# Gated cross attention and feed-forward on one core: the first three tiles' masks cut in two, the last unit's parts stacked, the skip term's sum split into two fp32r products

## The chip, the cores and the metric

One core of one Trainium2 chip (trn2) runs the whole program. The metric is the device time of an execution in microseconds, and the number given for a kernel is the median of its runs. Nothing is timed but the device program: numpy lays the inputs out before it.

## The reference

All sizes are fixed: B = 16 batches, D = 128 rows, L = 256 columns, 8 heads, so 16 groups of 8 rows. The kernel handles one group of all batches at a time: a tile of 16 x 8 = 128 rows by 256 columns, 16 tiles.

```python
def _L0_xattn_ref(v, k, bias, x1, x2, num_heads):
    kv = vr[:, :, :, None, :] * x2r[:, :, None, :, :]
    y = irfft(rfft(kv, n=2*L) * rfft(k, n=2*L), n=2*L)[..., :L]      # causal convolution with k
    y = y + kv * skip                                                # skip: one number per row of D
    out = jnp.einsum('bhijl,bhil->bhjl', y, x1r)

def _L0_ffn_ref(x, gate_w, up_w, down_w, gate_s, up_s, down_s):
    g = (xf @ gate_w.T) * gate_s          # INTER = 704
    u = (xf @ up_w.T) * up_s
    return ((silu(g) * u) @ down_w.T) * down_s

x = x + tanh(g_xattn) * _L0_xattn_ref(layernorm(x), k, fside, ctx, ctx, 8)
x = x + tanh(g_ffn)   * _L0_ffn_ref(layernorm(x), ...)
```

`gate_w`, `up_w` and `down_w` hold only -1, 0 and 1.

## The kernel before

**Attention of a tile.** v is the normalised x, c the context. A convolution is a product with a Toeplitz matrix, so the kernel forms, for each batch, the scores v^T c over the 8 rows of a head group, multiplies them by the Toeplitz matrix T (the mask), and multiplies the result by c again. `scores` (L954 to L967) makes the scores of a tile in three waves of four PSUM banks (`g_ps`), from `v_stk` and `c_stk`, in which high part and low part of the fp32 numbers are stacked on partitions so that one fp32r product gives nearly fp32. DMAs that SyncE issues fill the stacks (`stack_c`, `stack_v`, L255 to L282). VectorE multiplies three banks of a wave by T in one instruction (`mask_most`, L781). ScalarE copies the fourth out (`take_quarter`, L548) and GpSimd multiplies it (`mask_quarter`, L388). `mix` (L971 to L991) multiplies the masked scores by c (`cT_wide`) in fp32, and writes `out_ps`; its first part stands between the first and the second wave of the next tile, its second part between the second and the third.

**Skip term.** GpSimd forms `vbc` = v x bias x c (`skip_terms`, L371). `sum_skip` (L1006 to L1017) sums it over the rows of a head group by one fp32 product with the matrix `same_b` of ones and zeros. `skip_product` (VectorE, L796) multiplies by c and tanh(g), `add_skip` (GpSimd, L379) adds x into `xs`, and `residual1` (VectorE, L807) adds the attention: x1. In an even step `sum_skip` stands behind the first scores, in an odd step behind the second part of `mix`, directly ahead of the third scores.

**Feed-forward.** It works on pairs of tiles. After the second layernorm (`statistics2`, `center2`, `normalize2`) TensorE turns the tile (`turn_x`, L1002), ScalarE and VectorE split it into high and low fp32r parts (`xT_high` L573, `xT_low` L815), and `unit` forms 128 columns of gate and up (units 0 to 4) or 64 of each (unit 5, the last, REST = 64 columns), each by three fp32r products: high x high, low x high, high x low (`split_product`, L944 to L947). ScalarE applies silu (L583), VectorE multiplies by up (`times_up`, L822), ScalarE and GpSimd split the result (`h_high` L604, `h_low` L394), and `down` (L1042 to L1059) sums six units for each tile of the pair, again by three products (one fp32 product each in the first pair, L1057). The down weights are first multiplied by down_s x tanh(g) on GpSimd (`scale_down`, L400), so their low part is not zero; ScalarE and VectorE split them (`down_high` L599, `down_low` L835). `residual2` (L830) adds x1 to the sum in PSUM, and the result is stored.

**Order.** Every engine's order is written out by hand: tiles 0 to 3 one by one, then a loop over steps k = 4 to 19. In step k tile k is masked, tile k - 1 mixed. An odd step starts the pair (k - 3, k - 2) with units 0 to 3 and finishes the pair (k - 5, k - 4); an even step forms units 4 and 5 of the pair (k - 4, k - 3) and nearly all of its down products. One even and one odd step make a period. Statistics and splitting of tile k + 2's inputs (`statistics1`, `center1`, `normalize1`, `v_high`, `v_low`, `c_high`, `c_low`, `inverse_std1`) are spread between. Each engine works through its list in order, so a wait holds up all that stands behind it.

**Lead-in.** For tile 0 VectorE normalises (`early_normalize1`, L771), ScalarE rounds, GpSimd subtracts, and SyncE issues all six copies into the stacks. Ahead of the first scores TensorE multiplies the unit matrix 16 times (`keep_warm`, L1064).

## Time and profile before

| | us |
|---|---|
| median of 3 runs | 222.63 |
| lowest, highest | 222.28, 226.95 |
| the profiled execution, its own time | 222.93 |
| its span in the trace | 221.0 |
| TensorE busy | 201.1 |
| VectorE busy | 166.9 |
| ScalarE busy | 134.3 |
| GpSimd busy | 163.4 |

The span is what the trace covers, from the first to the last record; 1.93 us of the execution's own time lie around it. Busy times are those of one core over the span. A mean granted clock of 0.961 of TensorE's full speed stands beside them.

### The profile page before, as it was taken

To read this page: it belongs to the slowest core of one execution; us is meant where nothing else is said; L and a number is where in the kernel's file an instruction comes from. 1 tells how busy PE (TensorE), PEld (TensorE's weight loads), DVE (VectorE), ACT (ScalarE), POOL (GpSimd) and SP (SyncE) were. 2 spreads that over 40 slices of the span, in tenths; PEclk is the share of its full clock that TensorE was granted. 3 is DMA by queue.
4 is the path that set the end of the run, shared out by engine and by line. 5 is a ranking of instruction groups with operands and counts; after the bars stand their busy time and mean duration, and the time that the engine had idled before them with its cause. 6 is when DMAs were issued, how large, how long until landed. Compare 5 with 4: busy or idle time off the path is not lost.

```text
span 221.0 us, 6425 instructions
## 1 busy us (share of the span) xinstructions
PE 201.1 (91%) x2438; PEld 161.9 (73%) x2438; DVE 166.9 (76%) x307; ACT 134.3 (61%) x292; POOL 163.4 (74%) x202
## 2 busy tenths in 40 slices
PE   7556776979999999999999999999999999998994
PEld 7433443676968788696969697878878796978983
DVE  6886898899978878878788777977987778734231
ACT  3567565658665875668664967387648644454350
POOL 7786797997967799769986897789796965633240
PEclk9955899799999999999999999999999999999999
DMA  5879839153526051705262243511240101000101
GB/s 135 290 224 351 263 116 342 38 191 98 165 92 199 28 184 57 260 5 169 71 201 86 81 159 112 180 64 59 84 134 8 66 3 49 3 0 3 47 0 47
DMA packets 22213, 25.77 MB, mean 117 GB/s; under 512 B 2664, under 2 KB 18088, under 8 KB 22056
## 3 DMA queue, kind: packets, MB, share of 16 engines
q1 hardware_dynamic: 21616, 24.85, 34.3%
q10 hardware_dynamic: 568, 0.53, 0.7%
q8 instruction: 19, 0.31, 0.6%
q14 instruction: 10, 0.08, 0.1%
HBM read 10.69 MB, written 2.10 MB: 58 GB/s over the span
## 4 chain that ended last, share of the span: by engine, by line
PE 81%; DVE 13%; issue 1%; ACT 1%; DMA 1%; SPq 1%; POOL 0%; DVEq 0%; POOLq 0%
PE out_ps L989 20%; PE unit_ps L945 15%; PE unit_ps L947 13%; PE unit_ps L946 13%; PE g_ps L966 11%; DVE A L781 7%; PE out_ps L1016 4%; PE turn_ps L1002 3%; PE unit_ps L1057 2%; DVE h L822 1%; DMA v_stk<-v_sp 1%; ACT gate L583 1%; DVE wgu_lo L841 1%; DVE of_head L848 1%; SPq L280 1%
## 5 line engine op out<-in xcount | busy, mean ns | idle before, releaser
L781 DVE TENSOR_TENSOR A<-g_ps,ins 128x1536 f32<-128x1536 f32 x48 | 84.3, 1757 | 16.9 <-PE g_ps L966 16.0
L388 POOL TENSOR_TENSOR A<-Gs,ins 128x512 f32<-128x512 f32 x48 | 62.9, 1310 | 17.0 <-ACT Gs L548 16.8
L945 PE MATMUL unit_ps<-xT_hi,wgu_hi 128*128 128x256 f32 x176 | 52.1, 296 | 2.1 <-DVE wgu_lo L841 1.1
L989 PE MATMUL out_ps<-A,cT_wide 128*32 128x128 f32 (+1 forms) x1024 | 50.4, 339 | 0.0
L946 PE MATMUL unit_ps<-xT_lo,wgu_hi 128*128 128x256 f32 x176 | 49.3, 280 | 0.0
L947 PE MATMUL unit_ps<-xT_hi,wgu_lo 128*128 128x256 f32 x176 | 49.3, 280 | 0.0
L394 POOL TENSOR_TENSOR h_lo<-h,h_hi 128x256 fp32r<-128x256 f32 x42 | 30.9, 739 | 23.0 <-ACT h_hi L604 23.0
L548 ACT ACTIVATE Gs<-g_ps 128x512 f32<-128x512 f32 x48 | 28.5, 593 | 21.1 <-PE g_ps L966 20.0
L989 PEld LDWEIGHTS out_ps<-A,cT_wide 128*32 128x32 f32 x1024 | 28.8, 112 | 15.2 <-issue 4.5
L966 PE MATMUL g_ps<-c_stk,v_stk 32*128 32x128 f32 (+1 forms) x512 | 28.8, 322 | 11.8 <-DVE A L781 9.1
L966 PEld LDWEIGHTS g_ps<-c_stk,v_stk 32*128 32x128 f32 x512 | 19.6, 197 | 24.5 <-DVE A L781 11.4
L822 DVE SCALAR_TENSOR_TENSOR h<-unit_ps,scal,gate 128x256 f32<-128x256 f32 (+1 forms) x48 | 23.2, 482 | 18.6 <-ACT gate L583 18.3
L945 PEld LDWEIGHTS unit_ps<-xT_hi,wgu_hi 128*128 128x128 f32 x176 | 33.1, 188 | 4.1 <-DVE wgu_lo L841 1.3
L583 ACT ACTIVATE gate<-unit_ps,scal 128x256 f32<-128x256 f32 (+1 forms) x48 | 22.6, 472 | 19.3 <-PE unit_ps L947 18.6
L946 PEld LDWEIGHTS unit_ps<-xT_lo,wgu_hi 128*128 128x128 f32 x176 | 33.2, 188 | 0.0
L947 PEld LDWEIGHTS unit_ps<-xT_hi,wgu_lo 128*128 128x128 f32 x176 | 33.1, 188 | 0.0
L945 PE MATMUL unit_ps<-wd_hi,h_hi 128*128 128x256 f32 x84 | 24.5, 292 | 1.1 <-DVE h L822 1.1
L947 PE MATMUL unit_ps<-wd_hi,h_lo 128*128 128x256 f32 x84 | 23.7, 282 | 0.0
L946 PE MATMUL unit_ps<-wd_lo,h_hi 128*128 128x256 f32 x84 | 23.7, 282 | 0.0
L604 ACT ACTIVATE h_hi<-h 128x256 fp32r<-128x256 f32 x42 | 17.4, 413 | 9.8 <-DVE h L822 9.7
L362 POOL TENSOR_TENSOR v_sp<-v,v_sp 128x256 fp32r<-128x256 f32 x16 | 12.2, 765 | 7.7 <-ACT v_sp L511 7.7
L945 PEld LDWEIGHTS unit_ps<-wd_hi,h_hi 128*128 128x128 f32 x84 | 15.9, 189 | 2.4 <-DVE h L822 1.7
(70 smaller groups left out, 295.0 us busy)
## 6 DMA issues: line engine op xcount, KB each, us to landing
ins<-packed SPq DMA_DIRECT2D x29, 256.0 KB, 3.6
c_stk<-c_sp SPq DMA_DIRECT2D x48, 128.0 KB, 2.3
v_stk<-v_sp SPq DMA_DIRECT2D x48, 128.0 KB, 2.1
out<-res SPq DMA_DIRECT2D x16, 128.0 KB, 2.8
wgu<-gate_up SPq DMA_DIRECT2D x1, 1408.0 KB, 7.1
wd<-down SPq DMA_DIRECT2D x1, 640.0 KB, 4.8
...
```

Source lines behind the costliest of these rows:

```text
L388: nc.gpsimd.tensor_tensor(by_batch(A[:, a_slot(h, w), RG - 1, :], w), by_batch(Gs[:, w, :], w), T(h, w).unsqueeze(1).broadcast_to([P, n, B ...
L394: nc.gpsimd.tensor_tensor(h_lo[:, u, :], h_all[:, u, :], h_hi[:, u, :].bitcast(F32), ALU.subtract).then_inc(h_lo_ready, 1)
L548: nc.scalar.activation(Gs[:, w, :], g_ps[:, RG - 1, :], ACT.Copy).then_inc(quarter_out, 1)
L583: nc.scalar.activation(gate[lo:P, u % 2, :], unit_ps[0:rows, u % 2, 0:TOK], ACT.Silu, scale=scal[0:rows, GS + u:GS + u + 1]).then_inc(silu ...
L604: nc.scalar.activation(h_hi[:, u, :], h_all[:, u, :], ACT.Copy).then_inc(h_hi_ready, 1)
L781: nc.vector.tensor_tensor(by_batch(A[:, a_slot(h, w), 0:RG - 1, :].rearrange("p r n -> p (r n)"), w), by_batch(g_ps[:, 0:RG - 1, :].rearra ...
L822: nc.vector.scalar_tensor_tensor(out=h_all[lo:P, u, :], in0=unit_ps[lo:P, u % 2, at:at + TOK], scalar=scal[lo:P, US + u:US + u + 1], in1=g ...
L945: nc.tensor.matmul(dest, w_hi, a_hi, start=first, stop=False)
L946: nc.tensor.matmul(dest, w_hi, a_lo, start=False, stop=False)
L947: return nc.tensor.matmul(dest, w_lo, a_hi, start=False, stop=last)
L966: last = nc.tensor.matmul(g_ps[:, rg, n * width:(n + 1) * width], v_stk[rows, h % DEEP, bq, m], c_stk[rows, h % DEEP, bq, l], start=True, ...
L989: last = nc.tensor.matmul(out_ps[rg * QUAD:(rg + 1) * QUAD, mb * P:L], w_at, A[:, a_slot(h, w), rg, n * width:(n + 1) * width], start=((mb ...
```

## The change

*Sum of the skip term.* For tiles 4 to 15 ScalarE rounds `vbc` to fp32r (`skip_high`), GpSimd subtracts (`skip_low`), and TensorE multiplies `same_b` by the two parts. For an odd tile both parts are made in its own step, for an even tile at the end of the step before.

*Stacked last unit.* Unit 5 has 64 columns. Its high part stays on partitions 64 to 127 of `h_hi`, its low part is put on partitions 0 to 63 by VectorE (`rest_low`), and the down weights of the unit are loaded into both halves. Two products take the place of three.

*Scale of the down product.* The down weights stay as they are (only -1, 0, 1). VectorE multiplies the sum by down_s x tanh(g) (`scale_result`, 16 instructions) and adds x1 later (`residual2`, now out of SBUF). `scale_down` goes, and `down_low` moves to GpSimd.

*Lead-in.* In tiles 0 to 2 scores and masks come in two parts: the two outer row groups, of which VectorE masks one bank and GpSimd the other, then the two inner ones. `keep_warm` products stand between. Tile 0's normalising, rounding and subtraction are shared out anew, two of its copies are issued from ScalarE's queue, memsets move, and the loads come in another order. `xs` goes: `add_skip` writes into `skip`. x1 gets a fifth slot.

```diff
-XSLOTS = 4
+XSLOTS = 5
+FINE = 3
...
+def is_fine(h):
+    return h < FINE
...
+def has_split_sum(h):
+    return EARLY < h < H
...
-                        if C_PART[s] == part:
+                        if C_PART[s] == part and (h, s) != (0, STACK - 1):
...
-                        if V_PART[s] == part:
+                        if V_PART[s] == part and (h, s) != (0, 1):
...
+            def skip_low(h):
+                if not has_split_sum(h):
+                    return
+                pool.wait_ge(vbc_hi_ready, split_sums(h))
+                nc.gpsimd.tensor_tensor(vbc_lo[:, :], vbc[:, h % 2, :], vbc_hi[:, :].bitcast(F32), ALU.subtract
+                                        ).then_inc(vbc_lo_ready, 1)
...
-            def scale_down(u):
...
+            def down_low(n):
+                pool.wait_ge(wd_hi_ready, n + 1)
+                nc.gpsimd.tensor_tensor(wd_lo[:, 2 * n:2 * n + 2, :], wd[:, 2 * n:2 * n + 2, :],
...
                     c_low(upcoming(k))
+                    if k > EARLY + 1:
+                        skip_low(k)
                 mask_quarter(k, 1)
...
+                if k in (4, 5):
+                    down_low(0 if k == 4 else 2)
                 mask_quarter(k, 2)
+                if k == 4:
+                    down_low(1)
+                if b is None:
+                    skip_low(k + 1)
...
-                if has_split_down(b):
-                    h_low(b, 5)
...
+            def first_v_high():
+                act.wait_ge(centered1, 1)
+                act.wait_ge(rstd1_ready, 1)
+                nc.scalar.activation(v_sp[:, 0, 0, :], v[:, 0, :], ACT.Copy, scale=rstd[:, 0, 0:1]
+                                     ).then_inc(v_hi_ready, 1)
...
+            def skip_high(h):
+                if not has_split_sum(h):
+                    return
+                act.wait_ge(vbc_ready, h + 1)
+                act.wait_ge(skip_done, h)
+                nc.scalar.activation(vbc_hi[:, :], vbc[:, h % 2, :], ACT.Copy).then_inc(vbc_hi_ready, 1)
...
                     take_quarter(k, 0)
+                    skip_high(k)
                     c_high(upcoming(k))
...
                     take_quarter(k, 2)
+                    skip_high(k + 1)
                     if a is not None:
                         silu(a, 0)
...
+            def mask_outer(h, w):
+                dve.wait_ge(outer_done, waves(h, w))
...
+                nc.vector.tensor_tensor(by_batch(A[:, a_slot(h, w), 0, :], w), by_batch(g_ps[:, 0, :], w),
...
+            def mask_inner(h, w):
+                dve.wait_ge(g_done, waves(h, w))
...
-            def residual2(pair, s):
+            def scale_result(pair, s):
                 dve.wait_ge(down_done, pair + s + 1)
...
+                nc.vector.tensor_tensor(res[:, s, :], unit_ps[:, s, 0:L], wd_s[:, :], ALU.mult).then_inc(res_scaled, 1)
+
+            def residual2(pair, s):
+                dve.wait_ge(res_scaled, pair + s + 1)
+                nc.vector.tensor_tensor(res[:, s, :], res[:, s, :], x1[:, (pair + s) % XSLOTS, :], ALU.add
                                         ).then_inc(res_ready, 1)
...
+            def rest_low(pair):
+                dve.wait_ge(h_hi_ready, units(pair - 2, NU))
+                lo = P - REST
+                nc.vector.tensor_tensor(h_hi[0:REST, FULL, :], h_all[lo:P, FULL, :], h_hi[lo:P, FULL, :].bitcast(F32),
+                                        ALU.subtract).then_inc(rest_low_ready, 1)
...
                     mask_most(k, 2)
+                    if has_split_down(b):
+                        rest_low(b)
                     statistics2(k - 1)
...
                     if r is not None:
-                        residual2(r, 0)
-                        residual2(r, 1)
+                        scale_result(r, 0)
+                        scale_result(r, 1)
                     mask_most(k, 1)
...
                     skip_product(k)
-                    statistics1(upcoming(k))
+                    if r is not None:
+                        residual2(r, 0)
+                        residual2(r, 1)
                     if a is not None:
                         times_up(a, 1)
-                    if k == 5:
-                        down_low(1)
+                    statistics1(upcoming(k))
                     statistics2(k - 1)
...
                 if waves(h, w) > 1:
+                    pe.wait_ge(quarter_out, waves(h, w) - 1)
+                if is_fine(h):
+                    if waves(h, w) > 1:
+                        pe.wait_ge(outer_masked, waves(h, w) - 1)
+                    blocks(h, w, (0, RG - 1)).then_inc(outer_done, 1)
+                    keep_warm(between)
+                if waves(h, w) > 1:
                     pe.wait_ge(most_masked, waves(h, w) - 1)
...
+                blocks(h, w, (1, 2) if is_fine(h) else range(RG)).then_inc(g_done, 1)
...
                 pe.wait_ge(vbc_ready, h + 1)
+                if has_split_sum(h):
+                    pe.wait_ge(vbc_lo_ready, split_sums(h))
...
+                if has_split_sum(h):
+                    nc.tensor.matmul(out_ps[:, L:2 * L], same_b[:, :], vbc_hi[:, :], start=True, stop=False)
+                    last = nc.tensor.matmul(out_ps[:, L:2 * L], same_b[:, :], vbc_lo[:, :], start=False, stop=True)
...
-                    if has_split_down(pair):
+                    if has_split_down(pair) and u == FULL:
+                        nc.tensor.matmul(unit_ps[:, s, 0:L], h_hi[:, u, sl], wd_hi[:, u, :], start=False, stop=False)
+                        last = nc.tensor.matmul(unit_ps[:, s, 0:L], h_hi[:, u, sl], wd_lo[:, u, :], start=False,
+                                                stop=True)
```

The new instructions' places, engine by engine. First VectorE in an odd step of the loop, from the pass over the down product on (`res<-unit_ps`); before:

```order
L830 TENSOR_TENSOR res<-unit_ps,x 128x256 x2
L781 TENSOR_TENSOR A<-g_ps,ins 128x1536
L815 TENSOR_TENSOR xT_lo<-turn_ps,xT_hi 128x2x128
L807 SCALAR_TENSOR_TENSOR x<-out_ps,tanh_g,xs 128x256
L781 TENSOR_TENSOR A<-g_ps,ins 128x1536
L822 SCALAR_TENSOR_TENSOR h<-unit_ps,scal,gate 128x256
L796 SCALAR_TENSOR_TENSOR skip<-out_ps,tanh_g,ins 128x256
L745 BN_STATS stats<-ins 128x6
L747 BN_AGGR mv<-stats 128x2
L751 TENSOR_SCALAR neg_mean<-mv 128x1
L752 TENSOR_SCALAR var_eps<-mv 128x1
L822 SCALAR_TENSOR_TENSOR h<-unit_ps,scal,gate 128x256
```

The same stretch of VectorE's list now:

```order
L930 TENSOR_TENSOR res<-unit_ps,wd_s 128x256 x2
L879 TENSOR_TENSOR A<-g_ps,ins 128x1536
L913 TENSOR_TENSOR xT_lo<-turn_ps,xT_hi 128x2x128
L905 SCALAR_TENSOR_TENSOR x<-out_ps,tanh_g,skip 128x256
L879 TENSOR_TENSOR A<-g_ps,ins 128x1536
L920 SCALAR_TENSOR_TENSOR h<-unit_ps,scal,gate 128x256
L894 SCALAR_TENSOR_TENSOR skip<-out_ps,tanh_g,ins 128x256
L934 TENSOR_TENSOR res<-res,x 128x256 x2
L920 SCALAR_TENSOR_TENSOR h<-unit_ps,scal,gate 128x256
L812 BN_STATS stats<-ins 128x6
L814 BN_AGGR mv<-stats 128x2
L818 TENSOR_SCALAR neg_mean<-mv 128x1
```

Two additions (L934) and the second times_up (L920, h) now stand ahead of the statistics.

GpSimd in the same odd step and into its end; `A` is mask_quarter, `c_sp` c_low, `vbc` skip_terms, `v_sp` v_low; before:

```order
L388 TENSOR_TENSOR A<-Gs,ins 128x512
L355 TENSOR_TENSOR c_sp<-ins,c_sp 128x256
L388 TENSOR_TENSOR A<-Gs,ins 128x512
L371 TENSOR_TENSOR vbc<-vb,ins 128x256
L388 TENSOR_TENSOR A<-Gs,ins 128x512
L394 TENSOR_TENSOR h_lo<-h,h_hi 128x256
L341 TENSOR_TENSOR rstd<-var_eps,minus_half 128x1
L394 TENSOR_TENSOR h_lo<-h,h_hi 128x256
L362 TENSOR_TENSOR v_sp<-v,v_sp 128x256
```

GpSimd's list there now:

```order
L424 TENSOR_TENSOR A<-Gs,ins 128x512
L383 TENSOR_TENSOR c_sp<-ins,c_sp 128x256
L407 TENSOR_TENSOR vbc_lo<-vbc,vbc_hi 128x256
L424 TENSOR_TENSOR A<-Gs,ins 128x512
L401 TENSOR_TENSOR vbc<-vb,ins 128x256
L424 TENSOR_TENSOR A<-Gs,ins 128x512
L407 TENSOR_TENSOR vbc_lo<-vbc,vbc_hi 128x256
L430 TENSOR_TENSOR h_lo<-h,h_hi 128x256
L367 TENSOR_TENSOR rstd<-var_eps,minus_half 128x1
L430 TENSOR_TENSOR h_lo<-h,h_hi 128x256
L392 TENSOR_TENSOR v_sp<-v,v_sp 128x256
```

Two subtractions (L407) are new, the first for the odd tile itself, the second for the next even tile.

TensorE at the start of the program, from the first scores (`g_ps`) on; before:

```order
L966 MATMUL g_ps<-c_stk,v_stk 128x256 x16
L1016 MATMUL out_ps<-vbc,same_b 128x256
L966 MATMUL g_ps<-c_stk,v_stk 128x128 x16
L966 MATMUL g_ps<-c_stk,v_stk 128x256 x8
L989 MATMUL out_ps<-A,cT_wide 32x256 x12
```

TensorE's list there now, in which `unit_ps<-ident` is a warm-up product:

```order
L1207 MATMUL unit_ps<-ident 128x128 x6
L1091 MATMUL g_ps<-c_stk,v_stk 128x256 x8
L1207 MATMUL unit_ps<-ident 128x128 x2
L1091 MATMUL g_ps<-c_stk,v_stk 128x256 x4
L1207 MATMUL unit_ps<-ident 128x128 x3
L1091 MATMUL g_ps<-c_stk,v_stk 128x256 x4
L1146 MATMUL out_ps<-vbc,same_b 128x256
L1091 MATMUL g_ps<-c_stk,v_stk 128x128 x8
L1207 MATMUL unit_ps<-ident 128x128 x3
L1091 MATMUL g_ps<-c_stk,v_stk 128x128 x8
```

The scores of a wave come in two halves of 4 or 8 products, with warm-up products between them.

## Rows read from the trace of the kernel before

**Rows 1.** the page, busy us (share of the span) and instructions
```profile
PE 201.1 (91%) x2438; PEld 161.9 (73%) x2438; DVE 166.9 (76%) x307; ACT 134.3 (61%) x292; POOL 163.4 (74%) x202
```

**Rows 2.** busy us (instructions) by stage; clock, DMA share, GB/s
```profile
11.76:51.23 39.47, 29.20 (x381) 19.69 (x382) 33.21 (x53) 24.81 (x50) 32.17 (x36) 0.80 0.65 213
...
121.25:144.78 23.53, 23.53 (x303) 19.10 (x303) 19.16 (x37) 16.04 (x38) 19.62 (x25) 1.00 0.38 125
191.90:221.00 29.10, 24.07 (x236) 22.21 (x235) 8.94 (x24) 11.18 (x27) 9.77 (x14) 1.00 0.05 19
```

**Rows 3.** waits, whole span: who waited for whom, us, times, longest
```profile
PE g_ps L966 <- DVE A L781: 9.1, 6, 2.1
```

**Rows 4.** timeline, start of the work: start, length, engine, line, [idle before]
```profile
10.91 0.80 PE L966 MATMUL g_ps<-c_stk,v_stk 32*128 32x256 f32 x8 [2.65 <-DMA v_stk<-v_sp]
...
14.43 1.76 DVE L781 TENSOR_TENSOR A<-g_ps,ins 128x1536 f32<-128x1536 f32 x1 [0.91 <-PE g_ps L966]
...
51.23 1.76 DVE L781 TENSOR_TENSOR A<-g_ps,ins 128x1536 f32<-128x1536 f32 x1
```

**Rows 5.** groups of instructions by shape: busy us, mean ns, idle before
```profile
L781 DVE TENSOR_TENSOR A<-g_ps,ins 128x1536 f32<-128x1536 f32 x48 | 84.3, 1757 | 16.9 <-PE g_ps L966 16.0
L388 POOL TENSOR_TENSOR A<-Gs,ins 128x512 f32<-128x512 f32 x48 | 62.9, 1310 | 17.0 <-ACT Gs L548 16.8
...
L394 POOL TENSOR_TENSOR h_lo<-h,h_hi 128x256 fp32r<-128x256 f32 x42 | 30.9, 739 | 23.0 <-ACT h_hi L604 23.0
...
L815 DVE TENSOR_TENSOR xT_lo<-turn_ps,xT_hi 128x256 fp32r<-128x256 f32 x16 | 6.7, 416 | 1.2 <-ACT xT_hi L573 1.2
```

**Rows 6.** timeline, TensorE, around products of the sum
```profile
123.22 0.70 PE L1016 MATMUL out_ps<-vbc,same_b 128*128 128x256 f32 x2
123.84 0.42 PE L989 MATMUL out_ps<-A,cT_wide 128*32 128x256 f32 x4
...
134.47 0.39 PE L945 MATMUL unit_ps<-wd_hi,h_hi 128*128 128x256 f32 x1
134.70 0.28 PE L946 MATMUL unit_ps<-wd_lo,h_hi 128*128 128x256 f32 x1
134.82 0.28 PE L947 MATMUL unit_ps<-wd_hi,h_lo 128*128 128x256 f32 x1
...
139.07 0.70 PE L1016 MATMUL out_ps<-vbc,same_b 128*128 128x256 f32 x2
```

**Rows 7.** timeline, VectorE and ScalarE, first mask and end of a period
```profile
123.34 1.76 DVE L781 TENSOR_TENSOR A<-g_ps,ins 128x1536 f32<-128x1536 f32 x1 [0.89 <-PE g_ps L966]
...
144.12 0.14 DVE L752 TENSOR_SCALAR var_eps<-mv 128x1 f32<-128x1 f32 x1
144.18 0.47 DVE L822 SCALAR_TENSOR_TENSOR h<-unit_ps,scal,gate 128x256 f32<-128x256 f32 x1
...
144.30 0.51 ACT L494 ACTIVATE v<-ins,neg_mean 128x256 f32<-128x256 f32 x1 [0.41 <-DVE var_eps L752]
```

**Rows 8.** timeline, VectorE, the last two additions
```profile
217.34 0.78 DVE L830 TENSOR_TENSOR res<-unit_ps,x 128x256 f32<-128x256 f32 x2 [2.87 <-PE unit_ps L947]
```

**Rows 9.** timeline, ScalarE and GpSimd, from rstd to the odd tile's quarter
```profile
132.93 0.51 ACT L502 ACTIVATE v<-v,rstd 128x256 f32<-128x256 f32 x1 [0.90 <-POOL rstd L341]
...
135.30 0.51 ACT L564 ACTIVATE xn<-xn,rstd 128x256 f32<-128x256 f32 x1 [0.52 <-POOL rstd L348]
...
136.11 0.58 ACT L548 ACTIVATE Gs<-g_ps 128x512 f32<-128x512 f32 x1
...
136.77 1.29 POOL L388 TENSOR_TENSOR A<-Gs,ins 128x512 f32<-128x512 f32 x1 [0.86 <-ACT Gs L548]
```

**Rows 10.** timeline, VectorE and GpSimd, a collision
```profile
82.25 0.88 DVE L835 TENSOR_TENSOR wd_lo<-wd,wd_hi 128x512 fp32r<-128x512 f32 x1
...
82.63 1.65 POOL L388 TENSOR_TENSOR A<-Gs,ins 128x512 f32<-128x512 f32 x1
```

**Rows 11.** waits in the period 121.25 to 144.78
```profile
POOL h_lo L394 <- ACT h_hi L604: 1.4, 2, 1.1
```

400 lines of the change are left out of this document (237 added, 163 removed).

## The prediction

> **What bounds the kernel now.** The profiled execution took 222.93 us by its own time; its trace spans 221.0 us, and 1.93 us lie around it. The median of the three runs is 222.63, so the two agree within 0.15%. I work against 222.93.
>
> I read the busy times first, then the busy times by stage. TensorE is busy for 91% of the span, but that average hides two programs [rows 1]. From 121.25 to 144.78, one period of two tiles, TensorE is busy for all 23.53 us, VectorE for 19.16 and GpSimd for 19.62 [rows 2]. Such periods follow one another from tile 6 on. Ahead of them, from 11.76 to 51.23, TensorE works 29.20 of 39.47 us at a mean granted clock of 0.80, and VectorE 33.21: there VectorE is the bound, with 6.26 us of holes [rows 2]. The waits name the hole: VectorE and TensorE take turns, TensorE stands 9.1 us for the mask product, and VectorE waits 0.91 us for the scores ahead of the second mask [rows 3, 4]. At the end, 191.9 to 221.0, only TensorE's own chain is left.
>
> So each edit has to be priced by stage: in the lead-in by what it takes off VectorE's chain, in the periods by what it takes off TensorE, provided that nobody else is then late.
>
> **Lead-in (tiles 0 to 3).** The mask of a wave is cut into an outer part (one bank) and an inner one (two), and the scores likewise, so TensorE fills one part while VectorE masks the other. A whole mask takes 1757 ns for 1536 columns, a pass of 256 columns out of PSUM 416, so 1.05 ns for a column; by that the pieces take about 0.68 and 1.22 us, an estimate [rows 5]. The holes can close, at 0.15 us more work in each of nine waves. The start is earlier too: the last piece of v's stack waited for VectorE's normalising, ScalarE's rounding and GpSimd's subtraction, and SyncE's queue issued all three copies one after another. Two of these issues go to ScalarE's queue, the normalising goes into the rounding, and the subtraction to VectorE. I put the first scores at 9.7 instead of 10.91 and the first mask at 10.1 instead of 11.76 (ScalarE's and VectorE's work for tile 1 stands ahead of it) [rows 4]. Warm-up products between the scores stand where the granted clock fell to half (mean 0.80 over this stage), but VectorE's chain decides there, so I count nothing for the clock.
>
> Taken from both sides: if no hole stays, the first mask of tile 4, now at 51.23, is 6.3 + 1.6 = 7.9 us earlier; if only the start is earlier, 1.6. Following the new order with durations of rows through the four tiles I come to 44.5, 6.8 us earlier, with everyone ready in time. I take 5.4, for holes behind the weights' load and ScalarE's longer queue.
>
> **Periods, TensorE.** The sum of the skip term is one fp32 product; from its start to the next product's is 123.84 - 123.22 = 0.62 us. One fp32r product of this size costs 0.12 from start to start (134.70 to 134.82), and a change of shape 0.1 at either side, so two cost 0.44: the split saves 0.18 per tile [rows 6]. Over tiles 4 to 15: 12 x 0.18 = 2.2 us. The stacked last unit saves one of three products for each of two tiles in the seven pairs from the second on: 14 x 0.12 = 1.7 us. Ideal sum in a period: 0.36 + 0.24 = 0.60.
>
> **Periods, the others.** Three moves go the other way. (1) VectorE: the down product's scale now costs a pass of its own. The two additions of the residual move behind skip_product of the odd tile, and the statistics of tile k + 2 move behind them and behind times_up. Now the moments are there at 144.26 and ScalarE centers at 144.30, having waited 0.41 [rows 7]. Two more passes of 0.39 (the two at 217.34 take 0.78 together) and one of 0.47 stand ahead: 1.2 us later [rows 7, 8]. Behind center1 on ScalarE stand h_high, silu of unit 2, normalize1 and v_high; silu of unit 2 is what VectorE needs ahead of the even tile's first mask. (2) GpSimd gets two subtractions of 0.74 (as h_lo's [rows 5]) and loses one: 19.62 + 0.74 = 20.4 us in a period. (3) In the odd step vbc_lo is the third thing GpSimd does, behind mask_quarter and c_low, and TensorE needs it before it may give out the third wave.
>
> I set the even tile's first mask to 0 and follow the chain with the rows' durations. v_low is 0.8 us later than now, and from there GpSimd runs without a hole: v_low, rstd2, add_skip, the first mask_quarter at 2.2, to inverse_std1 ending at 9.95. Then normalize1 10.0, v_high 10.5, v_low 11.0, rstd2 11.7, normalize2 12.35, times_bias 12.75, take_quarter of the odd tile 13.15 to 13.75 (now 12.77: 136.11 less 123.34, the mask's start). The ladder stands in the trace: normalize1 at 132.93 after 0.90 of waiting for rstd, normalize2 at 135.30 after 0.52 for the other rstd, take_quarter 136.11, mask_quarter 136.77 after 0.86 for the copy [rows 7, 9]. Then mask_quarter 13.8, c_low 15.0, vbc_lo 15.7 to 16.45. TensorE is there now at 15.7 (139.07 less 123.34) and would be there 0.6 earlier [rows 6, 7]; it gets vbc_lo at 16.5 and ends the sum at 16.95. The third scores follow, two units, silu, times_up and the moved additions, moments at 22.55, center1, silu of unit 2 23.4, times_up 23.9, the next even mask at 24.35. A period is 24.35 instead of 23.55: 0.8 us longer, although TensorE has 0.6 less to do.
>
> Bounds of a period: 0.6 shorter, if vbc_lo were always there; 1.9 longer, if the collisions below come on top. I take 0.8 longer. From the mask of tile 6 to that of tile 14 there are four: +3.2 us. The nearest rows for an operation that no row shows (vbc_lo, wd_lo on GpSimd, rest_low) are h_lo's 0.74 on GpSimd and, on VectorE, xT_lo's 0.42 and wd_lo's 0.88 for twice the columns; I take 0.74, 1.4 and 0.45 [rows 5, 10].
>
> The first period (tiles 4 and 5) carries GpSimd's new subtraction of the down weights: three of 128x512, each about 1.4 (twice 0.70), where six products of 128x256 went. Two stand in tile 4's step, ahead of inverse_std1, so normalize1, take_quarter of tile 5 and vbc_lo of tile 5 come late: by the same walk +1.9 us (bounds -0.5 and +3). In the last pair no tile is prepared any more, the ladder is short and the saving shows: -0.4. **Tail:** behind the last product there were two additions in 0.78 us [rows 8]; now one scaling stands ahead of two additions. +0.75, less the saved products of two pairs' last units: +0.3.
>
> Sum: 222.93 - 5.4 + 1.9 + 3.2 - 0.4 + 0.3 = **222.5 us**.
>
> **A collision to weigh.** While VectorE subtracted wd_lo at 82.25 (both inputs in SBUF, 0.88 us), GpSimd's mask_quarter at 82.63 took 1.65 us instead of a mean 1.31 [rows 5, 10]. The moved additions and rest_low are of that kind, where the old addition read PSUM. The Trainium skill says the same in "GPSIMD Engine Reference", 1. Specifications: GpSimd shares its SBUF interfaces with VectorE and contends with instructions that have two SBUF inputs; the trace agrees. By the row at 82.63, three such passes in a period cost GpSimd up to 3 x 0.35 = 1.05 us.
>
> **Rivals.** (a) *TensorE stays the bound.* For it: TensorE is at 100% now and GpSimd at 83% of a period, so by busy time alone all the work fits. Against it: the order above, where vbc_lo is made just before its use. Time: 222.93 - 5.4 - 2.2 - 1.7 + 0.75 = 214.4. Between it and the forecast lie cases in which the ladder costs half: 218. (b) *Slower: the collisions fall on the ladder.* If the additions and rest_low each stretch a GpSimd operation that the next step waits for, a period is 0.8 + 1.05 = 1.85 longer. Four make 7.4, the first adds 1.0 to its 1.9: 222.93 - 5.4 + 2.9 + 7.4 - 0.4 + 0.3 = 227.7. It decides from about 0.9 us of stretch per period on. For it: the row at 82.63. Against it: the additions fall where GpSimd often waits for h_hi (1.4 us of a period [rows 11]), rest_low beside a short power. (c) *The lead-in does not do what it says*: the cut masks wait for ScalarE's copies or for stacks behind the 1.4 MB of weights, and only 3 us are won: 224.9.
>
> **How the numbers follow.** Forecast 0.50; (a) 0.14, and halfway to it 0.16; (c) 0.12; (b) 0.08. About 2% (4.5 us) is what a measurement of this kernel can tell from no change: below 218.2 is faster, above 227.1 slower. (a) and a third of the halfway cases give 0.19 faster; (b) and a little of (c) 0.09 slower; 0.72 within. The range leaves out most of (a) and (b): 217.5 to 226.5.
>
> **What would show each step.** Right: the gap from a period's start to the next grows to 24 to 24.7 us; TensorE shows a wait of 0.5 us or more for vbc_lo ahead of the sum in odd tiles; center1 waits more for the moments; the first mask of tile 4 starts near 46; in tile 5's step TensorE stands for over 1 us. Wrong: periods of 23.0 with TensorE at 100% (then rival a); GpSimd's mask_quarter mean well over 1.4 us (b); the mask of tile 4 after 48 (c). If the sum's two products take over 0.6 us, the split saves nothing even there.

## The result, and the profile after

The changed kernel takes 225.92 us (median of 4 runs, 225.83 to 226.03), the kernel before 222.77 (4 runs); the ratio is 1.015, with a 95% interval of 1.013 to 1.017. The forecast was 222.5, within 217.5 to 226.5. The time lies inside the range, but the change made the kernel slower by 1.5%, and the forecast had it level. In some executions of the kernels below (three of six of the last one of experiment 8, one of four of the first series in experiment 3) TensorE's granted clock stood at its lower level for part of the first 30 us (a mean of 0.66 from 10 to 30 us in the two that were profiled), and such an execution was about 6 us longer; the ratios leave it out.

The page of the changed kernel, busy us, share and instructions:

```profile
PE 205.8 (92%) x2488; PEld 168.3 (75%) x2488; DVE 174.8 (78%) x336; ACT 136.3 (61%) x308; POOL 165.1 (74%) x202
```

The busy times by stage (columns as in [rows 2]): lead-in, its last tile, first period, one later period, the end.

```profile
10.32:45.20 34.88, 33.65 (x432) 25.54 (x432) 32.42 (x61) 24.48 (x51) 29.60 (x33) 1.00 0.65 217
...
33.70:45.20 11.50, 11.45 (x148) 9.12 (x148) 10.90 (x23) 9.20 (x20) 8.73 (x10) 1.00 0.19 54
...
45.20:71.91 26.71, 24.62 (x292) 19.49 (x292) 21.67 (x40) 17.02 (x40) 23.45 (x26) 1.00 0.47 153
122.15:147.27 25.12, 23.45 (x301) 19.00 (x300) 20.83 (x41) 16.25 (x39) 20.28 (x26) 1.00 0.36 117
172.39:224.20 51.81, 45.11 (x511) 39.03 (x510) 29.55 (x58) 23.55 (x54) 23.41 (x30) 1.00 0.08 27
```

For comparison, tile 3's stage in the kernel before (busy times), and two masks that cut its span in the same way, the first of tile 6 and of tile 14 (timeline).

```profile
37.25:51.23 13.98, 12.73 (x149) 9.74 (x138) 12.64 (x26) 8.65 (x19) 11.82 (x14) 0.88 0.40 130
```

```profile
75.64 1.76 DVE L781 TENSOR_TENSOR A<-g_ps,ins 128x1536 f32<-128x1536 f32 x1 [0.35 <-PE g_ps L966]
...
170.44 1.76 DVE L781 TENSOR_TENSOR A<-g_ps,ins 128x1536 f32<-128x1536 f32 x1 [0.89 <-PE g_ps L966]
```

From these the 3.2 us between the spans (224.2 against 221.0) come out in four terms. The first mask of tile 4 comes at 45.20 instead of 51.23 [rows 4]: 6.03 won. The first period is 26.71 instead of 75.64 - 51.23 = 24.41: 2.30 lost. The four periods from tile 6 to tile 14 last 172.39 - 71.91 = 100.48 instead of 94.80: 5.68 lost. The rest is 51.81 instead of 50.56: 1.25 lost. In a steady period TensorE, without a hole before [rows 2], now stands 25.12 - 23.45 = 1.67 us.

Where it stands and who is late, in the odd step of that period (TensorE, ScalarE and GpSimd, rows of other work left out):

```profile
131.78 0.55 POOL L367 TENSOR_TENSOR rstd<-var_eps,minus_half 128x1 f32<-128x1 f32 x1
...
132.42 0.51 ACT L546 ACTIVATE v<-v,rstd 128x256 f32<-128x256 f32 x1 [1.62 <-POOL rstd L367]
...
135.60 0.57 ACT L606 ACTIVATE Gs<-g_ps 128x512 f32<-128x512 f32 x1
...
136.26 1.29 POOL L424 TENSOR_TENSOR A<-Gs,ins 128x512 f32<-128x512 f32 x1 [0.86 <-ACT Gs L606]
...
138.19 0.73 POOL L407 TENSOR_TENSOR vbc_lo<-vbc,vbc_hi 128x256 fp32r<-128x256 f32 x1
...
139.03 0.36 PE L1143 MATMUL out_ps<-vbc_hi,same_b 128*128 128x256 f32 x1 [0.84 <-issue]
139.22 0.28 PE L1144 MATMUL out_ps<-vbc_lo,same_b 128*128 128x256 f32 x1
139.43 0.33 PE L1091 MATMUL g_ps<-c_stk,v_stk 32*128 32x128 f32 x4
```

This is the ladder of [rows 9], one rung longer: take_quarter, mask_quarter, c_low, vbc_lo, and TensorE's sum 0.11 behind the end of vbc_lo, after 0.84 of waiting. The two products cost 139.43 - 139.03 = 0.40 instead of 0.62.

The end of the same period, VectorE, ScalarE and GpSimd:

```profile
142.66 0.47 DVE L894 SCALAR_TENSOR_TENSOR skip<-out_ps,tanh_g,ins 128x256 f32<-128x256 f32 x1
...
143.05 1.30 DVE L934 TENSOR_TENSOR res<-res,x 128x256 f32<-128x256 f32 x2
...
143.27 0.80 POOL L430 TENSOR_TENSOR h_lo<-h,h_hi 128x256 fp32r<-128x256 f32 x1 [0.47 <-ACT h_hi L659]
144.28 0.47 DVE L920 SCALAR_TENSOR_TENSOR h<-unit_ps,scal,gate 128x256 f32<-128x256 f32 x1
...
145.66 0.51 ACT L536 ACTIVATE v<-ins,neg_mean 128x256 f32<-128x256 f32 x1 [2.00 <-DVE var_eps L819]
...
147.27 1.75 DVE L879 TENSOR_TENSOR A<-g_ps,ins 128x1536 f32<-128x1536 f32 x1
```

center1 now waits 2.00 for the moments, 0.41 before [rows 7]. The two additions take 1.30, where I had put 0.78 [rows 8]. The view of that line alone, for 142 to 145, takes them apart (least, median and most ns, first and last start):

```profile
L934 DVE TENSOR_TENSOR res<-res,x x2: 415/692/968, 143.1 to 143.4; 128x256 f32<-128x256 f32 x2
```

The first takes its 415 ns. The second starts at 143.4, while GpSimd's h_low runs from 143.27 to 144.07, and ends about 0.3 behind it. The timeline of all eight pairs has five at 1.30, one at 1.48 (67.51, in tile 5's step, beside a vbc_lo of 0.92 and an h_low of 0.91, so there GpSimd pays a little too) and the last two, with GpSimd idle nearly all the time, at 0.75. The groups by shape give their mean; the pass out of PSUM keeps its 416 ns, and GpSimd's mask_quarter its mean:

```profile
L424 POOL TENSOR_TENSOR A<-Gs,ins 128x512 f32<-128x512 f32 x48 | 62.6, 1304 | 7.5 <-ACT Gs L606 7.4
...
L934 DVE TENSOR_TENSOR res<-res,x 128x256 f32<-128x256 f32 x16 | 9.5, 634 | 0.0
L407 POOL TENSOR_TENSOR vbc_lo<-vbc,vbc_hi 128x256 fp32r<-128x256 f32 x12 | 9.0, 751 | 0.0
L930 DVE TENSOR_TENSOR res<-unit_ps,wd_s 128x256 f32<-128x256 f32 x16 | 6.0, 416 | 2.7 <-PE unit_ps L1193 2.7
L435 POOL TENSOR_TENSOR wd_lo<-wd,wd_hi 128x512 fp32r<-128x512 f32 x3 | 3.9, 1299 | 0.0
```

At the start of the first period TensorE meets a wait that the forecast does not have, ahead of tile 4's sum:

```profile
46.42 0.36 PE L1143 MATMUL out_ps<-vbc_hi,same_b 128*128 128x256 f32 x1 [1.27 <-issue]
```

GpSimd makes that vbc_lo from 45.58 to 46.32, behind both inverse_std. At the end of the program the scaling stands at 219.93 and the additions at 220.60, 0.75 long, GpSimd being idle.

### The profile page after: what moved, and what is told of

Its sections match the earlier page's. It is cut to its first block, busy times and chain, and to the rows that moved or that the text cites. A ratio compares the mean times of both kernels' runs of the same rounds, so it can differ in the third digit from the quotient of the medians.

```text
span 224.2 us, 6605 instructions
## 1 busy us (share of the span) xinstructions
PE 205.8 (92%) x2488; PEld 168.3 (75%) x2488; DVE 174.8 (78%) x336; ACT 136.3 (61%) x308; POOL 165.1 (74%) x202
## 4 chain that ended last, share of the span: by engine, by line
PE 43%; POOL 20%; DVE 16%; issue 9%; ACT 7%; DMA 2%; SPq 0%; DVEq 0%; ACTq 0%; POOLq 0%
PE out_ps L1113 11%; PE g_ps L1091 7%; POOL A L424 7%; PE unit_ps L1061 7%; PE unit_ps L1063 5%; PE unit_ps L1062 5%; POOL h_lo L430 5%; DVE res L934 3%; PE unit_ps L1199 2%; ACT gate L641 2%; POOL rstd L374 2%; DVE h L920 2%; DVE A L867 2%; POOL v_sp L392 2%; DVE skip L894 2%
## 5 line engine op out<-in xcount | busy, mean ns | idle before, releaser
L879 DVE TENSOR_TENSOR A<-g_ps,ins 128x1536 f32<-128x1536 f32 x39 | 68.5, 1756 | 8.7 <-PE g_ps L1091 8.0
L424 POOL TENSOR_TENSOR A<-Gs,ins 128x512 f32<-128x512 f32 x48 | 62.6, 1304 | 7.5 <-ACT Gs L606 7.4
L1113 PE MATMUL out_ps<-A,cT_wide 128*32 128x128 f32 (+1 forms) x1024 | 48.0, 329 | 0.0
L430 POOL TENSOR_TENSOR h_lo<-h,h_hi 128x256 fp32r<-128x256 f32 x35 | 26.3, 754 | 17.6 <-ACT h_hi L659 17.6
L920 DVE SCALAR_TENSOR_TENSOR h<-unit_ps,scal,gate 128x256 f32<-128x256 f32 (+1 forms) x48 | 23.1, 482 | 20.5 <-ACT gate L641 20.5
L1091 PE MATMUL g_ps<-c_stk,v_stk 32*128 32x128 f32 (+1 forms) x512 | 29.7, 305 | 4.1 <-DVE A L879 1.8
L659 ACT ACTIVATE h_hi<-h 128x256 fp32r<-128x256 f32 (+1 forms) x42 | 17.3, 411 | 8.7 <-DVE h L920 8.6
L1061 PE MATMUL unit_ps<-wd_hi,h_hi 128*128 128x256 f32 x70 | 20.3, 291 | 0.8 <-DVE h L920 0.8
L1063 PE MATMUL unit_ps<-wd_hi,h_lo 128*128 128x256 f32 x70 | 19.8, 282 | 0.0
L1062 PE MATMUL unit_ps<-wd_lo,h_hi 128*128 128x256 f32 x70 | 19.7, 281 | 0.0
L367 POOL TENSOR_TENSOR rstd<-var_eps,minus_half 128x1 f32<-128x1 f32 x16 | 9.5, 593 | 10.8 <-DVE var_eps L819 10.8
L392 POOL TENSOR_TENSOR v_sp<-v,v_sp 128x256 fp32r<-128x256 f32 x14 | 10.4, 740 | 9.3 <-ACT v_sp L555 9.3
```

What stands on the lines that cost most here:

```text
L424: nc.gpsimd.tensor_tensor(by_batch(A[:, a_slot(h, w), RG - 1, :], w), by_batch(Gs[:, w, :], w), T(h, w).unsqueeze(1).broadcast_to([P, n, B ...
L430: nc.gpsimd.tensor_tensor(h_lo[:, u, :], h_all[:, u, :], h_hi[:, u, :].bitcast(F32), ALU.subtract).then_inc(h_lo_ready, 1)
L659: nc.scalar.activation(h_hi[lo:P, u, :], h_all[lo:P, u, :], ACT.Copy).then_inc(h_hi_ready, 1)
L879: nc.vector.tensor_tensor(by_batch(A[:, a_slot(h, w), 0:RG - 1, :].rearrange("p r n -> p (r n)"), w), by_batch(g_ps[:, 0:RG - 1, :].rearra ...
L920: nc.vector.scalar_tensor_tensor(out=h_all[lo:P, u, :], in0=unit_ps[lo:P, u % 2, at:at + TOK], scalar=scal[lo:P, US + u:US + u + 1], in1=g ...
L1061: nc.tensor.matmul(dest, w_hi, a_hi, start=first, stop=False)
```

## The experiments

"Period" is the steady one, tile 10's or tile 12's first mask to the next even tile's, read from the windows; each edit is against the changed kernel unless it says otherwise.

**1. The split sum undone.**

```diff
-    return EARLY < h < H
+    return False
```

> The changed kernel with the skip term's sum of tiles 4 to 15 as one fp32 product again, no skip_high and no skip_low; all else as changed. Theory A (two causes: vbc_lo late on GpSimd for the odd tile, and the moved additions ahead of the moments): the wait ahead of the odd sum goes, the sum costs 0.62 instead of 0.40 from start to next start, the ladder of GpSimd is 0.74 shorter; the part from the sum's end to the next even mask stays. So a period falls from 25.12 to about 24.4, and the time from 225.9 to 222.5 to 223.5. Rival B (only the order of VectorE's additions and their collision with GpSimd count): a period stays within 0.2 of 25.1, time 225 to 226. Rival C (the split alone makes all of the loss): a period of 23.4 to 23.7, time 219 to 220.

Measured: 222.32 us, ratio to the kernel before 0.997 (0.993 to 1.002); the period is 24.42:

```profile
121.34:145.76 24.42, 23.78 (x302) 18.97 (x300) 20.82 (x40) 15.63 (x37) 18.88 (x24) 1.00 0.36 120
```

The period is theory A's (the time 0.2 under its range); rivals B and C fall.

**2. The moved additions put behind the moments.**

```diff
                     skip_product(k)
-                    if r is not None:
-                        residual2(r, 0)
-                        residual2(r, 1)
+                    statistics1(upcoming(k))
                     if a is not None:
                         times_up(a, 1)
-                    statistics1(upcoming(k))
+                    if r is not None:
+                        residual2(r, 0)
+                        residual2(r, 1)
```

> The changed kernel with the two additions (residual2) of an odd step moved behind statistics1 and times_up of unit 1, where statistics1 stands first again as in the kernel before; the split sum stays. Theory A: center1 gets the moments 1.3 + 0.45 = 1.7 us earlier, silu of unit 2 and the even mask follow; then unit 2's chain is set by TensorE's units, about 0.4 to 0.8 of the 1.42 per period come back: period 24.3 to 24.7, time 222 to 224. Rival B (the collision costs wherever it falls): period 24.9 to 25.1, time 225 to 226. Rival C (late vbc_lo alone): period unchanged at 25.1 within 0.1, time 225.9.

Measured: 220.34 us, ratio 0.986 (0.979 to 0.993), period 24.00:

```profile
118.90:142.90 24.00, 23.06 (x301) 18.93 (x302) 20.20 (x40) 16.74 (x40) 20.36 (x26) 1.00 0.37 123
```

The move costs 1.12 per period, where theory A had at most 0.8, and the time lies 1.7 under its range; rivals B and C fall. The two additions take 0.75 here (140.59 to 141.34, behind h_low). Their old place cost the last pair 0.8 too: from tile 14's first mask to the end 51.0 instead of 51.81.

**3. Both.** The edits of 1 and 2 in one kernel, run in two series.

> Both edits of the two runs before in one kernel: fp32 sum, additions behind the moments. Theory A: TensorE becomes the bound again, with the stacked unit's 0.24 less than before: period 23.4 to 23.6, time 218.5 to 220 with the lead-in's 6 us and the tail as they are. If VectorE's extra passes or GpSimd's stretched passes still set the period (rival B), it is 24 or more, time above 221.

> The same kernel as the one with both edits (fp32 sum, additions behind the moments), whose profile fell into a run with a clock of 0.61 in the lead-in. Five rounds for its interval, and a profile to read the first period, 24.51 there against 26.71 in the changed kernel, behind a lead-in at full clock. Theory A: first mask of tile 4 at 45.2 within 0.5, first period 24.4 to 25.0 (the same two causes, not GpSimd's subtraction of the down weights, made the first period long), periods 23.33, time 215.9 to 216.3, ratio 0.965 to 0.975. Rival H (the down weights' subtraction costs the first period its 1.9, hidden in that profile by the late start): first period 26 or more, time then not below 217.

Measured: 216.04 us (0.967, 0.959 to 0.975) and 216.41 (0.970, 0.966 to 0.974). The busy times by stage of the second, first period and a later one:

```profile
45.86:70.48 24.62, 24.60 (x291) 19.18 (x292) 21.30 (x39) 16.89 (x38) 20.89 (x24) 1.00 0.46 148
117.16:140.51 23.35, 23.35 (x301) 18.88 (x302) 20.19 (x40) 15.97 (x38) 18.98 (x24) 1.00 0.39 126
```

The first time is 2.5 us under the range of the first of the two: its periods were right within 0.1, but the first period and the last pair came back too. The second misses its expectation by little, 0.1 in the time and 0.2 in the first mask of tile 4 (45.86). TensorE is without a hole again, and a period is 0.2 shorter than before the change, which is the stacked unit's 0.24. The two causes add up: 25.12 = 23.35 + 0.70 + 1.12, less 0.05. The first period is 24.62 although GpSimd still subtracts the down weights there, so rival H falls.

**4. The odd tile's vbc_lo made in the step before,** with as much work (from tile 7 on). A first form, with two buffers for each part, found no room in SBUF (64 bytes of a partition needed, 32 left) and has no time; this one keeps the single buffers.

On ScalarE it stands in the even step between normalize2(k - 1) and times_bias, on GpSimd at the even step's end; the calls in the odd step go.

```diff
                     normalize2(k - 1)
+                    if k > EARLY + 1:
+                        skip_high(k + 1)
                     times_bias(upcoming(k))
...
                 add_skip(k)
+                if b is not None and k > EARLY + 1:
+                    skip_low(k + 1)
```

> The changed kernel with another order for the odd tiles' parts from tile 7 on: ScalarE rounds vbc behind normalize2 of the even step before, and GpSimd subtracts at the end of that step, ahead of the odd tile's first mask_quarter, where it waits 0.86 for take_quarter. As much work on each engine; same buffers. The run without the split sum brought a period from 25.12 to 24.44. Theory A (the order, not the work, costs those 0.68): period 24.4 to 24.7, the 0.84 of waiting ahead of the odd sum gone, time 222.5 to 224. Rival D (the extra GpSimd work costs it, wherever it stands, since GpSimd runs without a hole from the even mask to the odd tile's take_quarter and behind it): period 25.0 or more, time 225.5 or more.

Measured: 224.46 us (1.011, 1.008 to 1.015), period 24.69. Theory A gets its period, and misses its time by 0.5. TensorE's 0.84 is gone, but scores(odd, 1) now wait for take_quarter:

```profile
135.86 0.51 PE L1096 MATMUL g_ps<-c_stk,v_stk 32*128 32x256 f32 x8 [0.54 <-ACT Gs L608]
```

ScalarE's extra rounding stands ahead of take_quarter. So order explains 0.43 of the 0.70, and this placing makes a wait of its own; rival D falls.

**5. The additions read from PSUM.** They add x1 to the skip term's sum, so the output leaves out the down product; they stand ahead of skip_product.

```diff
+                dve.wait_ge(skip_done, min(pair + 6, H))
-                nc.vector.tensor_tensor(res[:, s, :], res[:, s, :], x1...
+                nc.vector.tensor_tensor(res[:, s, :], out_ps[:, L:2 * L], x1...
```

> The changed kernel with the two additions read from PSUM instead of SBUF (the skip term's sum plus x1, so the output leaves out the down product), one place earlier, ahead of skip_product; the order is else the same. It tells the collision from the order. Theory A (a part of the lost time is that two SBUF passes of VectorE take 0.65 instead of 0.38 each beside GpSimd's subtractions): the two take 0.75 to 0.80 instead of 1.30, the moments come 0.5 earlier, period 24.6 to 24.8, time 223.5 to 224.5. Rival E (order alone; the stretch is hidden): period within 0.1 of 25.12, time 225.9.

Measured: 222.41 us (0.998, 0.993 to 1.003), 1.1 under theory A's range since the first period and the last pair gain as well, and a period of 24.57. Rival E falls. The two additions take 0.75:

```profile
139.98 0.75 POOL L407 TENSOR_TENSOR vbc_lo<-vbc,vbc_hi 128x256 fp32r<-128x256 f32 x1
...
140.58 0.75 DVE L935 TENSOR_TENSOR res<-out_ps,x 128x256 f32<-128x256 f32 x2
...
141.19 0.74 POOL L430 TENSOR_TENSOR h_lo<-h,h_hi 128x256 fp32r<-128x256 f32 x1 [0.46 <-ACT h_hi L659]
```

They no longer stand beside h_low, though: one place earlier they run from 140.58 to 141.33, mostly in the hole between vbc_lo (to 140.73) and h_low (from 141.19), with some 0.15 of overlap at either side. So the run prices the stretch, 0.55 of the 1.12, and leaves 0.57 for the order; whether the operand in PSUM or the earlier place took the stretch away it does not tell. A place alone can do it: in experiment 2 both inputs come out of SBUF and the two take 0.75.

**6. and 7. Both orders mended, the split sum kept.** First the edits of 2 and 4 together, then ScalarE's rounding moved ahead of normalize1, where it waits for rstd.

> Both orders mended with the split sum kept: the additions behind the moments and the odd tile's parts in the step before. Theory A: TensorE is the bound, 0.36 less per period than without the split sum (23.33): period 22.95 to 23.1, time 214.5 to 215.5 where the lead-in runs at full clock. Rival D (GpSimd's extra work sets the ladder): period 23.6 to 24.0, time 218 to 220.5, no better than the run with the moments alone.

> As the kernel with both orders mended and the split sum kept, but ScalarE rounds vbc for the odd tile in the even step behind h_high of unit 5, where ScalarE waits for rstd, and no longer between normalize2 and times_bias, where the 0.41 stand ahead of take_quarter of the odd tile. That kernel has a period of 23.57 and 218.3 us. Theory A (the ladder's order on ScalarE costs what is left, TensorE is the bound after it): period 22.95 to 23.25, time 215.5 to 217. Rival D (GpSimd's extra 0.74 in the ladder of a step sets it): period within 0.15 of 23.57, time 218 to 218.7; then the kernel without the split sum (216.0) stays the faster one.

Measured: 218.31 us (0.983, 0.981 to 0.984) with a period of 23.56, next to rival D's figures; then 216.92 (0.973, 0.968 to 0.977) with 23.26, at the edge of theory A's:

```profile
117.66:140.92 23.26, 23.08 (x301) 18.92 (x302) 20.09 (x39) 16.80 (x40) 20.30 (x26) 1.00 0.39 126
```

GpSimd's work is the same in both, so the rung on ScalarE cost the 0.30 between them, and not GpSimd's load.

**8. Tiles 4 and 5.** The same order for tile 5 too; then tile 4's sum as one fp32 product again, in that kernel and alone in the changed one (`EARLY + 1 < h < H` in the diff of 1, and one product less counted in `split_sums`).

> As the kernel that rounds vbc for the odd tile ahead of normalize1 of the even step, but for tile 5 too, so that no odd tile is left in the old order. That kernel has a first period of 25.73 (45.36 to 71.09) where the one without the split sum has 24.62, and periods of 23.25 against 23.34. Theory A: the first period falls to 24.6 to 25.0, the time from 216.9 to 215.6 to 216.2, which ties with or passes the kernel without the split sum (216.0 and 216.4). Rival D (GpSimd's load in tile 4's step, with two subtractions of the down weights there, holds it up): first period 25.4 or more, time 216.6 to 217.

> As the kernel with both orders mended for all odd tiles and the split sum kept, but tile 4's sum is one fp32 product again, so the split starts at tile 5. That kernel has a first period of 25.57 and 217.0 us, and TensorE waits 1.28 there ahead of tile 4's sum, for the vbc_lo that GpSimd makes at 45.61 behind both inverse_std. Theory I (that wait made what was left of the first period): first period 24.4 to 24.8, time 215.7 to 216.2, level with the kernel without the split sum (216.0 and 216.4) or just below. Rival D (GpSimd's load in tile 4's step): first period 25.2 or more, time 216.6 to 217.

> The changed kernel with tile 4's sum alone as one fp32 product; all else as changed. In it TensorE waits 1.27 ahead of tile 4's sum (46.42). Theory I: the first period of 26.71 shrinks by 0.7 to 1.2 (the sum itself costs 0.2 more), to 25.5 to 26.0, periods stay at 25.12, time 224.7 to 225.3. Rival J (VectorE's late moments hide it: the wait at tile 4 is off the path): first period within 0.3 of 26.71, time 225.6 to 226.1.

Measured: 216.99 us (0.975, 0.971 to 0.979) with a first period of 25.57, rival D's figures; then 215.98 (0.971, 0.968 to 0.974) with 24.45:

```profile
46.34:70.79 24.45, 24.37 (x291) 19.18 (x292) 20.60 (x40) 17.02 (x40) 21.43 (x25) 1.00 0.48 149
117.33:140.57 23.24, 23.06 (x301) 18.93 (x302) 20.11 (x40) 16.76 (x40) 20.32 (x26) 1.00 0.39 127
```

Alone, in the changed kernel, the edit gives 224.98 to 225.29 us in the three executions at full clock (1.011, 1.006 to 1.016). By these times theory I is right twice: tile 4's split costs 1.0 us in the mended kernel and 0.7 in the changed one, although GpSimd still subtracts the down weights in tile 4's step. The windows of the two profiled executions do not show where. Their first periods are 1.12 shorter (24.45 for 25.57, and 25.59 for 26.71), but only because they start later: there TensorE stood ahead of tile 4's first scores instead, 0.79 us in the one and 1.12 in the other, for a reason that the trace does not name. In the one alone in the changed kernel:

```profile
51.62 0.51 PE L1091 MATMUL g_ps<-c_stk,v_stk 32*128 32x256 f32 x8 [1.12 <-issue]
...
52.68 1.50 PE L1113 MATMUL out_ps<-A,cT_wide 128*32 128x256 f32 x24
```

From the third mask of tile 3 (46.55) to the mix behind the sum that is 6.13 us, and 6.09 in the changed kernel (40.73 to 46.82). The whole sum of experiment 3, whose scores did not stand, has 5.09 (41.28 to 46.37):

```profile
45.30 0.51 PE L1091 MATMUL g_ps<-c_stk,v_stk 32*128 32x256 f32 x8
...
46.37 1.50 PE L1113 MATMUL out_ps<-A,cT_wide 128*32 128x256 f32 x24
```

The difference, 1.0 us, is that of the times.

**9. The down weights' subtraction moved** to the ends of tile 5's and tile 6's steps.

> The changed kernel with GpSimd's three subtractions of the down weights (1.30 each) moved from the steps of tiles 4 and 5 to the ends of the steps of tiles 5 and 6, behind add_skip; the weights' low part is first needed late in tile 6's step. It asks whether they made the first period long, as the prediction had it (+1.9 of its +2.30). If they did: the first period goes from 26.71 to 24.8 to 25.3, and what they cost in tile 6's step comes on top there (1 to 2 us); Theory A (the late moments and the odd tile's vbc_lo made it long, as in every period): the first period stays at 26.0 to 26.7, and the sum of the first two, 51.84 now, gets no smaller than 51.3; time 225.5 to 227.

Measured: 233.37 us (1.049, 1.043 to 1.055). The first period falls by 0.68 to 26.03, to theory A's figure and not by the 1.4 to 1.9 of the forecast's reading; it also starts 0.43 later, so the first mask of tile 6 comes only 0.25 earlier. Theory A's time missed by 6 us, since the next period took 32.77 instead of 25.13: TensorE stood 6.2 us in it, 3.1 of them in one wait for `wd_lo`, and its mean granted clock was 0.90.

```profile
PE unit_ps L1062 <- POOL wd_lo L435: 3.1, 1, 3.1
```

```profile
71.66:104.43 32.77, 26.57 (x301) 21.54 (x300) 22.72 (x40) 16.51 (x39) 24.21 (x29) 0.90 0.28 90
```

**10. The lead-in.** Whole masks in tiles 0 to 2 with the warm-up products kept; no warm-up products from the first scores on; and the kernel before with three warm-up products ahead of each wave of tiles 0 to 2.

```diff
             def mask_inner(h, w):
+                return mask_most(h, w)
...
-                blocks(h, w, (1, 2) if is_fine(h) else range(RG)).then_inc(g_done, 1)
+                blocks(h, w, range(RG)).then_inc(g_done, 1)
```

```diff
-                    keep_warm(between)
...
-            keep_warm(6)
...
-            keep_warm(12)
```

```diff
                 if waves(h, w) > 1:
+                    pe.wait_ge(quarter_out, waves(h, w) - 1)
+                    if h < EARLY:
+                        warm(3)
                     pe.wait_ge(most_masked, waves(h, w) - 1)
-                    pe.wait_ge(quarter_out, waves(h, w) - 1)
```

> The changed kernel with whole masks and whole waves of scores in tiles 0 to 2 too (one VectorE pass of 1536 columns, scores in one piece, the warm-up products kept ahead of them). It prices the cut. Theory A: the cut closes the holes; whole masks bring back some 0.5 of hole in each of nine waves less 0.15 of work, so the first mask of tile 4 goes from 45.2 to 48 to 49.5 and the time from 225.9 to 229 to 230. Rival F (the granted clock, kept full by the warm-up products, made the lead-in's gain, not the cut): the first mask of tile 4 stays within 1 us of 45.2, time 226 to 227.

> The changed kernel without the warm-up products from the first scores on (the 16 ahead of everything stay). Theory F (the warm-up products hold the granted clock at its upper level, and that is most of the lead-in's gain): the mean granted clock from 10 to 30 us falls from 1.0 to 0.5 to 0.8, the first mask of tile 4 goes from 45.2 to 48.5 to 51, time 229 to 232. Rival G (VectorE's chain decides, the clock costs nothing, as the prediction had it): the first mask of tile 4 stays within 1 us of 45.2, time 225.5 to 227.

> The kernel before, with three warm-up products (about 0.7 us) ahead of each wave of scores of tiles 0 to 2, given out before TensorE waits for the mask; nothing else. Theory F: the granted clock stays at its upper level through the lead-in, the scores and the mix come back in half the time, and the first mask of tile 4 goes from 51.23 to 46.5 to 48.5; time 218.5 to 220.5. Rival G: the first mask of tile 4 stays at 50.5 to 51.5, time 222 to 223.5.

Measured: 226.34, 229.66 and 224.58 us (the last 1.005, 1.001 to 1.009, slower than the kernel before). Their first masks of tile 4 stand at 46.26, 48.78 and 51.28. The lead-ins of the three:

```profile
10.59:46.26 35.67, 31.64 (x432) 23.56 (x432) 31.95 (x53) 24.67 (x51) 29.47 (x33) 1.00 0.65 212
```

```profile
10.00:48.78 38.78, 31.98 (x384) 21.24 (x380) 32.69 (x62) 24.55 (x52) 29.91 (x33) 0.82 0.62 198
```

```profile
11.60:51.28 39.68, 34.29 (x429) 25.87 (x430) 33.02 (x54) 24.67 (x50) 32.56 (x36) 0.90 0.65 213
```

The cut is worth 1.1 us at the mask and 0.4 in the median time: rival F has its time, and its mask but for 0.06. Without warm-up products the mean granted clock falls to 0.82, between its levels of 1.2 and 2.4 GHz, the mask is 3.6 us later and the time 3.7: theory F again. The step of tile 3 shows it best, with whole masks and then without warm-up products:

```profile
34.68:46.26 11.58, 11.45 (x148) 9.10 (x148) 10.90 (x24) 9.28 (x20) 8.81 (x10) 1.00 0.22 67
```

```profile
35.54:48.78 13.24, 13.08 (x148) 9.52 (x148) 11.12 (x24) 9.29 (x20) 8.87 (x10) 0.87 0.16 49
```

VectorE's busy time is nearly the same, 10.90 and 11.12; the step is 1.7 us longer at the lower clock. The products do not always hold the clock: in the trace of experiment 8's last kernel, which has all of them, its mean from 10 to 30 us is 0.66. In the kernel before, warm-up products gain nothing: the mask is rival G's, and the time 1.1 over its range. But they brought its clock only to 0.90, so whether its order would gain at full clock stays open.

## Why the prediction was wrong

**The period, the step that failed.** The forecast gave it +0.8; it is +1.57 in three of four, and +0.97 in the first, whose predecessor was itself 24.16 (75.64 to 99.80). Over the four that is 5.68 instead of 3.2, 2.5 of the 3.4 us that are missing; the last pair and the end miss another 1.35 and the first period 0.4, and the lead-in gives 0.6 back. So the forecast of no change was wrong, and that the time still lies inside the range is in part luck. The chain was the right one: late moments, the ladder, vbc_lo last, a wait of 0.84 where "0.5 us or more" was asked for. Its size was wrong in one term, "the two at 217.34 take 0.78 together". That price was read where GpSimd is idle [rows 8]; beside h_low they take 1.30. Experiment 5 puts the collision at 0.55 per period, and 0.8 + 0.55 is 1.35. For the other 0.2 the nearest reading is the ladder, 0.38 later than my walk (sum at 16.88 behind the mask instead of 16.5); that was not tried.

**The collision, weighed the wrong way round.** I put nothing for it into the sum, and in rival (b) let GpSimd pay, 3 x 0.35 a period. That did not happen: mask_quarter's mean is 1304 ns, 1310 before [rows 5] (one of the 48, at 47.65 beside a subtraction of the gate weights that VectorE began at 47.27, took 2.02). VectorE paid, its second addition being the later one. The rows of the two additions, 415 and 968 ns, show it, and so do the 0.75 for both in experiment 2, where they stand behind h_low. The Trainium skill has both halves of this in "SBUF — State Buffer", Who interferes with whom: a VectorE instruction with two SBUF inputs contends with a GpSimd instruction that reads SBUF, one with at most one, outside the two-port modes, does not, and whichever issues first keeps the shared port while the other blocks. The trace agrees: second addition at 143.4, h_low already there from 143.27 to 144.07.

**What was missed behind the additions.** times_up of unit 1 stood behind them too, and unit 3 may not start before it. By this order the move cost the last pair as well, in which no moments of a coming tile are wanted: the forecast's -0.4 for it, and +0.3 for the tail, came out together at +1.25. Experiment 2 gives 0.8 of it back; what is left against the kernel before is 51.0 - 50.56 = 0.4.

**The first period: size near by luck, cause wrong.** +1.9 was forecast, +2.30 came. I laid it on GpSimd's subtraction of the down weights. Moved away, these give 0.68 at most (each took 1.30, where I had estimated 1.4). Tile 4's sum, waiting 1.27 for its vbc_lo, costs 0.7 to 1.0 by the times; I had costed the split for odd tiles only, and took tile 4's parts as ready. Of the +2.30 some 0.9 is no loss of the period either: before, the third mask of tile 3 stood 5.40 ahead of the first of tile 4 (45.83 to 51.23), now 4.47. From that third mask to the first mask of tile 6 it was 29.81 us before (to 75.64), is 31.18 in the changed kernel, 29.20 with both edits of experiment 3, and 29.75 with the split kept but for tile 4.

**The lead-in: right sum by luck, wrong shares.** -5.4 was forecast, -6.03 came (start 1.44, tiles 0 to 2 another 2.11, tile 3's step 13.98 to 11.50 another 2.48). I laid it on the start and on the holes that the cut closes, and counted "nothing for the clock". The start came as said, but the cut gives 1.1, and the warm-up products hold 3.6. Without them tiles 0 to 2 take 25.54 us, as long as before (25.49), and tile 3's step, in which no mask is cut, takes 13.24. So 1.74 of that step's 2.48 goes with the clock (its mean was 0.88 before, and 0.87 without the products). The other 0.74 goes with VectorE's busy time, 12.64 before and 11.12 there: in this step it does one subtraction of the gate weights less, which GpSimd took, and one of the turned tile less. That share was only read; no run took it alone. (The prediction's walk to 44.5 is 6.7 us earlier than 51.23, not 6.8; it changes nothing.)

**What held.** The split saves 0.22 on TensorE per tile (forecast 0.18) and the stacked unit 0.2 per period (0.24). Both savings were real and neither could be seen, since the changed kernel had left TensorE's bound; with both orders mended and tile 4 left out the change gives 215.98. That kernel does not stand apart from the one without the split sum (216.04 and 216.41), so in the time a gain of the split sum is not shown.

Of the rivals, (a) is what the mended kernel comes near to (215.98 against 214.4), (b) had nearly the right size (+1.85 a period, and the time lies between the forecast and it) with the wrong engine paying, and (c) fell. What stays open: why the split sum, mended, shortens a period by 0.09 only, 23.26 against 23.35, where the sum would give 0.36 by the forecast and 0.44 by the 0.22 measured (TensorE is busy for 0.27 less and stands for 0.18).
